# The running state of a segment maximum kept in PSUM by ScalarE

**Profiler page.** The page is one execution under the profiler, slowest core; times in us unless marked ns, Lnnn a source line. Parts: engine busy times, 40 slices in busy tenths (PEclk is TensorE's granted clock), DMA queues, the critical chain, the costliest instruction groups (busy, mean ns, idle before and its releaser), DMA issues. The chain is left out here.

```text
span 5138.4 us, 23833 instructions
## 1 busy us (share of the span) xinstructions
PE 1134.4 (22%) x4119; PEld 728.1 (14%) x4119; DVE 3334.7 (65%) x6972; ACT 435.9 (8%) x1091; POOL 3548.0 (69%) x3661
## 2 busy tenths in 40 slices
PE   4233321116233221006222210007900000000005
PEld 3122211114111110005111100005500000000003
DVE  4777777665444444436345533337579999999997
ACT  4000000002000000004000000005300000000001
POOL 0777777764777777764777777763377777777764
PEclk9555555557555555558555555558955555555557
DMA  4566656653566666655666666654377787777773
GB/s 132 186 208 204 204 202 205 204 190 108 200 214 210 209 212 207 204 194 172 216 201 212 213 214 208 204 183 122 139 225 243 244 243 243 244 244 244 242 225 115
DMA packets 331366, 1039.45 MB, mean 202 GB/s; under 512 B 71129, under 2 KB 132198, under 8 KB 297808
## 3 DMA queue, kind: packets, MB, share of 16 engines
q0 software_dynamic: 206896, 619.92, 40.1%
q1 hardware_dynamic: 124320, 418.01, 22.2%
HBM read 649.96 MB, written 388.11 MB: 202 GB/s over the span
## 5 line engine op out<-in xcount | busy, mean ns | idle before, releaser
L489 POOL DMA_INDIRECT G<-tab,ix x2349 | 2317.9, 987 | 725.8 <-issue 671.0
L519 DVE SCALAR_TENSOR_TENSOR G<-G,pass_lists 128x256 f32<-128x256 f32 x2349 | 1035.2, 477 | 1441.1 <-DMA G<-tab,ix 1440.8
L1503 POOL DMA_INDIRECT kv<-kvtab,dst_ix x936 | 885.9, 947 | 285.1 <-issue 271.7
L611 PE MATMUL tail<-ident,h 128*128 128x128 f32 x294 | 95.4, 427 | 1064.2 <-DVE U L580 1045.2
L1692 PE MATMUL trio<-ident,state 128*128 128x128 f32 x6 | 2.0, 430 | 1313.6 <-DVEq L1714 1313.6
L1552 DVE TENSOR_TENSOR kv<-kv,wide 128x3072 f32<-128x3072 f32 x78 | 261.2, 3349 | 35.7 <-DMA kv<-kvtab,dst_ix 34.4
L1568 DVE TENSOR_REDUCE s<-kv 128x96 f32<-128x3072 f32 x78 | 260.9, 3345 | 0.0
L876 PE MATMUL trio<-hot 128*128 128x196 bf16 x783 | 143.1, 367 | 504.9 <-DVE hot L855 504.9
L1314 POOL DMA_INDIRECT pool<-hist,nix x147 | 138.7, 944 | 114.0 <-DVE nix L1320 82.9
L611 PEld LDWEIGHTS tail<-ident,h 128*128 128x128 f32 x294 | 42.1, 201 | 1170.6 <-issue 1150.3
L594 ACT ACTIVATE hT<-tail 128x256 f32<-128x256 f32 x147 | 56.3, 383 | 1674.5 <-PE tail L611 1674.5
(11 more groups left out here) (350 smaller groups left out, 3547.1 us busy)
## 6 DMA issues: line engine op xcount, KB each, us to landing
hist<-G SPq DMA_DIRECT2D x261, 1152.0 KB, 4.8
G<-tab,ix POOLq DMA_INDIRECT x2349, 3.0
ahist<-state SPq DMA_DIRECT2D x78, 408.0 KB, 4.2
tab<-o SPq DMA_DIRECT2D x147, 128.0 KB, 1.8
kv<-kvtab,dst_ix POOLq DMA_INDIRECT x936, 3.8
h<-tab SPq DMA_DIRECT2D x98, 128.0 KB, 5.1
G<-tab SPq DMA_DIRECT2D x98, 128.0 KB, 2.4
kvtab<-okv SPq DMA_DIRECT2D x49, 256.0 KB, 2.0
```

The costliest lines, as they stand in the source:

```text
L489: g.indirect_dma_start(G[b][:, k, :], None, tab, bass.IndirectOffsetOnAxis(ix[:, b, k:k + 1], 0)).then_inc(s_eg[b].sem, 16)
L519: ins = v.scalar_tensor_tensor(out=G[b][:, k, :], in0=before, scalar=reset[:, at:at + 1], in1=G[b][:, k, :], op0=ALU.add, op1=ALU.max)
L611: t = pe.transpose(self.turned[:, k * P:(k + 1) * P], self.h[:, b, k * P:(k + 1) * P], ident[:, :])
L1503: g.indirect_dma_start(kvs[n % KB][:, k, :], None, kvtab, bass.IndirectOffsetOnAxis(dst_ix[:, at:at + 1], 0)).then_inc(s_kv[n % KB], 16)
```

**Starting point.**

- median of 3 executions: 5135.96 us (5135.08 to 5139.02)
- profiled execution, its own time: 5140.19 us
- its span: 5138.4 us
- GpSimd (POOL) busy: 3548.0 us, 69%
- VectorE (DVE) busy: 3334.7 us, 65%
- TensorE (PE) busy: 1134.4 us, 22%
- ScalarE (ACT) busy: 435.9 us, 8%
- DMA, mean over the span: 202 GB/s

**Computes.**

```python
def _pool_max(h, edge_src, edge_dst):
    pooled = jax.ops.segment_max(h[edge_src], edge_dst, num_segments=N)
    ...
    return jnp.where((cnt > 0)[:, None], pooled, jnp.zeros((), h.dtype))
...
h1 = jax.nn.relu(embeddings @ Wp1.T + bp1)
p1 = _pool_max(h1, edge_src, edge_dst)
x = jax.nn.relu(jnp.concatenate([embeddings, p1], axis=1) @ Wm1.T + bm1)
p2 = _pool_max(x, edge_src, edge_dst)
y2 = jax.nn.relu(jnp.concatenate([x, p2], axis=1) @ Wm2.T + bm2)
x = _layernorm(y2 + x, ln2_g, ln2_b)
p3 = _pool_max(x, edge_src, edge_dst)
...
```

**Patch.** After each step of the chains ScalarE copies the folded rows of chains 0 and 1, and then that of chain 2, from the buffer G into two areas of PSUM. The next folds read the state from there and no longer from the neighbouring row of G. VectorE and ScalarE hand over by two new counts. The evacuation and the product of a layer tile are done one batch later, their place in the order of TensorE and VectorE moves, and in the first pass the two one-hot comparisons change their place among the folds and wait for the state.

```diff
 def max_pass(G, side, tiles, marks=None):
+    state = bank[3][:, 0:2 * D].rearrange("p (c f) -> p c f", c=2)
+    state2 = bank[6][:, D:2 * D]
...
-            chain.link(v.memset(G[UB - 1][:, J - C:J, :], 0.0))
...
-            done = [0] * J
+            v.memset(G[UB - 1][:, J - C:J, :], 0.0).then_inc(c_fold.sem, 2)
             def fold(k):
                 def stage(i, b):
                     n, (j, c) = i * UB + b, divmod(k, C)
+                    step = n * STEPS + j
                     if k == 0:
                         v.wait_ge(s_eg[b].sem, s_eg[b].base + (i * (16 * J) + 16 * J))
-                    if k == C - 1 and n:
-                        v.wait_ge(c_batch.sem, c_batch.of(i, b - 1, UB))
-                    elif j or n:
-                        v.wait_ge(chain.sem, done[k - C if j else k - C + J])
-                    before = G[b][:, k - C, :] if j else G[(b - 1) % UB][:, J - C + c, :]
-                    at = c * (CH // C) + n * STEPS + j
-                    ins = v.scalar_tensor_tensor(out=G[b][:, k, :], in0=before, scalar=reset[:, at:at + 1],
+                    if c != 1:
+                        v.wait_ge(c_state.sem, c_state.base + 2 * step + (2 if c else 1))
+                    at = c * (CH // C) + step
+                    ins = v.scalar_tensor_tensor(out=G[b][:, k, :], in0=state2 if c == 2 else state[:, c, :], scalar=reset[:, at:at + 1],
                                                  in1=G[b][:, k, :], op0=ALU.add, op1=ALU.max)
-                    if k == J - 1:
-                        ins.then_inc(c_batch.sem, 1)
-                    else:
-                        done[k] = chain.inc(ins)
+                    if c:
+                        ins.then_inc(c_fold.sem, 1)
...
             def store(i, b):
-                sp.wait_ge(c_batch.sem, c_batch.of(i, b, UB))
+                sp.wait_ge(c_fold.sem, c_fold.base + 2 + 2 * STEPS * (i * UB + b + 1))
...
         @blk.scalar
         def _(a):
+            def keep_state(step):
+                n, j = divmod(step, STEPS)
+                of = G[n % UB][:, j * C:(j + 1) * C, :]
+                a.wait_ge(c_fold.sem, c_fold.base + 2 * step + 3)
+                a.activation(state, of[:, 0:2, :], ACT.Copy).then_inc(c_state.sem, 1)
+                a.wait_ge(c_fold.sem, c_fold.base + 2 * step + 4)
+                a.activation(state2, of[:, 2, :], ACT.Copy).then_inc(c_state.sem, 1)
+            def keep_step(j):
+                def stage(i, b):
+                    step = (i * UB + b) * STEPS + j
+                    if step < NB * STEPS - 1:
+                        keep_state(step)
+                return stage
             fill, evac = tiles.scalar(a)
-            staged(a, NB, UB, fill + side.scalar(a, evac))
+            keep_state(-1)
+            staged(a, NB, UB, [(0, keep_step(0))] + side.scalar(a, evac) + fill + [(0, keep_step(j)) for j in range(1, STEPS)])
...
 class LayerInput:
-        return [(0, relu, NT)] if self.from_x else [], (0, evac, NT)
+        return [(0, relu, NT)] if self.from_x else [], (1, evac, NT)
...
-        return (0, turn, NT), (0, multiply, NT)
+        return (0, turn, NT), (1, multiply, NT)
...
 class Degrees:
-    KEEP_AT = 4
+    KEEP_AT = 7
...
-        def make(to, key, width):
+        def make(to, key, width, j):
             def stage(i, b):
                 n = i * UB + b
+                v.wait_ge(c_state.sem, c_state.base + 2 * (n * STEPS + j) + 2)
...
-        return {0: [(0, perm)], 2: [(0, make(self.low, self.key_low, self.LOW))],
-                6: [(0, make(self.high, self.key_high, self.HIGH))]} | self.sort.fillers(v, False)
+        fillers = {0: [(0, perm)], 4: [(0, make(self.high, self.key_high, self.HIGH, 1))]} | self.sort.fillers(v, False)
+        fillers[1] = [(0, make(self.low, self.key_low, self.LOW, 0))] + fillers[1]
+        return fillers
...
-        return [(0, self.sort.swap(pe, False)), turn_tile, (0, count), multiply_tile]
+        return [multiply_tile, (0, self.sort.swap(pe, False)), turn_tile, (0, count)]
...
 class Sorting:
-    KEEP_AT = 4
+    KEEP_AT = 7
...
-        return [(0, self.sort.swap(pe, True)), turn_tile, multiply_tile]
+        return [multiply_tile, (0, self.sort.swap(pe, True)), turn_tile]
...
 class Spread:
-        return [turn_tile, multiply_tile]
+        return [multiply_tile, turn_tile]
```

More of the change, by code:

```diff
@@ L206, in gnn_kernel @@
         c_eix, c_taken, c_batch, c_w, c_e = (Count(sem(n)) for n in ("c_eix", "c_taken", "c_batch", "c_w", "c_e"))
+        c_fold, c_state = Count(sem("c_fold")), Count(sem("c_state"))
         s_held = {"vector": sem("s_held_v"), "pool": sem("s_held_p")}
@@ L553, in _ @@
                 def _(a):
+                    def keep_state(step):
[11 more added lines that the diff above has]
+                        return stage
                     fill, evac = tiles.scalar(a)
-                    staged(a, NB, UB, fill + side.scalar(a, evac))
+                    keep_state(-1)
+                    staged(a, NB, UB, [(0, keep_step(0))] + side.scalar(a, evac) + fill + [(0, keep_step(j)) for j in range(1, STEPS)])
             c_eix.close(NB)
-            c_batch.close(NB)
+            c_fold.close(2 * NB * STEPS + 2)
+            c_state.close(2 * NB * STEPS)
             for b in range(UB):
```

**After the run.** Faster: a run takes 1.6% less time than it did.

The changed kernel takes 5052.28 us (5050.14 to 5054.60) against 5135.52 us for the kernel before, measured beside it: a ratio of 0.9837, with a 95% interval of 0.9825 to 0.9849.

The account below looks back on a forecast made before the run. GpSimd's gathers were taken to bound the max passes. Savings of 50 us in two passes and 6 in the third sum to 56, taken as 48 for other VectorE instructions: 5088 us, between 5060 and 5130.

Parts of the forecast that it names:

- What bounds the passes: Three max passes: GpSimd's 2,349 gathers, busy 2317.9 us, set the time; VectorE, ScalarE and the stores only have to keep up.
- Why gathers are slowed: Max passes: folds with two SBUF operands contend with GpSimd; a gather meeting them took 1.26 us against 0.94 undisturbed.
- the term for the third pass: Third max pass: folds cost about 0.008 us per gather, so removing the slowing saves 6 us over 783 gathers.
- the first two passes, 50 us forecast: First two max passes: 1.282 us per gather over 1.25, so 0.032 us each, 50 us for 1,566 gathers.
- The 8 us taken off for other VectorE instructions: Max passes: some of the 56 us sum belongs to VectorE instructions other than folds, so 48 was taken.
- The new loop: Copy, fold, fold, copy through ScalarE: 1.7 us a step, 5.1 a batch, fitting within the 11.3 us of nine gathers.
- The prediction's case for a slower kernel, 5214 us: First two passes: loop and fillers delay stores, GpSimd waits 0.45 us in each of 174 batches; chance of slower 0.12.

**Why the prediction had the side right and the size too small.**

**The main cause.** A fold, the VectorE instruction that takes the maximum of a chain's state and a gathered row, holds up a gather that starts while it runs if both its operands lie in SBUF, and the change takes one of them out of SBUF. With the same ScalarE copies, waits and order, but the state in SBUF (and one weight tile loaded anew, 2.8 us), the kernel took 5132.5 us; with the state in PSUM 5052.3 us, and before 5135.5 us. With the state of one chain in three in PSUM it took 5107.1 us. The later tile products and the new order alone gave 5133.0 us. So the place of the operand is the cause, and the rest of the change is what it takes to put it there. The rest may bring a few us of its own: with all of it but the place, the gathers were busy 10.7 us less than before, out of the 87.4 us of the whole change.

**What bounds the passes: right.** The prediction said that GpSimd's gathers set the time and that the others only have to keep up. The gathers became 87.4 us shorter, the profiled span 87.8 us, and the gathers' idle time stayed (725.8 and 725.5 us).

**Why gathers are slowed: right, though only guessed from a few lines of the timeline.** The prediction took it for contention on SBUF between GpSimd and a fold with two SBUF operands. In the trace before, a gather that finds a fold running 0.13 us after its start is late by the rest of that fold, and 625 such gathers lose 89.1 us in all. So the gather waits for the fold to end; it is not slowed in proportion to the time that it runs beside folds. The Trainium skill, page "SBUF — State Buffer", section "Who interferes with whom", says that a VectorE instruction with two SBUF inputs contends with a GpSimd instruction that reads SBUF, and that one with at most one SBUF input outside the two-port modes does not. The runs agree: in the changed kernel 745 gathers meet a fold and lose 0.7 us.

**What failed: the term for the third pass.** The prediction took 0.008 us per gather, 6 us for the pass, from a stretch of 100 us in which VectorE had little besides folds; the pass gave 25.1 us. The mean of 0.949 us behind that term was misread. It divides 75.93 us, the busy time inside the stretch, by 80 gathers, two of which the edges of the stretch cut: 0.01 us of the first lies inside, and 0.38 of the 1.13 us of the last. With every gather counted whole, the group of gathers from 3000 to 3100 us of the kernel before reads

```profile
L489 POOL DMA_INDIRECT G<-tab,ix x80 | 77.6, 970 | 24.4 <-issue 22.2 <-DMA hist<-G 2.1
```

which is 25 ns over the 945 of an undisturbed gather, or 20 us for 783 gathers. The rest of the miss is the choice of the stretch. The whole pass was busy 772.21 us before, 986 ns a gather, as long as in the other passes. In the quiet stretch the folds run in a row whose start is set by the landing of the gathers, and about one gather in a batch of nine is late: 9 of the 79 that start there, by 1.9 us together. In these lines, from a batch further on, it is late by 0.13 us:

```profile
3247.07 2.46 DVE L519 SCALAR_TENSOR_TENSOR G<-G,pass_lists 128x256 f32<-128x256 f32 x6 [7.60 <-DMA G<-tab,ix]
3248.08 1.08 POOL L489 DMA_INDIRECT G<-tab,ix  x1 [0.30 <-issue]
```

Earlier in the pass VectorE has other work between the folds. From 2700 to 2800 us folds hold up 25 of the 76 gathers that start there, by 4.7 us together, and the mean is 1006 ns:

```profile
L489 POOL DMA_INDIRECT G<-tab,ix x77 | 77.5, 1006 | 23.5 <-issue 21.3 <-DMA hist<-G 2.1
```

What the waiting costs hangs on how the two engines lie to each other in time, and one quiet stretch does not give it.

**What also was too small: the first two passes, 50 us forecast, 62.3 measured** (29.0 and 33.3). The prediction divided a stretch of 200 us by 156 gathers, one of which the edge cut. One gather more or less in such a count is 0.008 us per gather, or 13 us over two passes. Counted whole, the 156 gathers last 983 ns on average, 38 more than an undisturbed one, which gives 60 us:

```profile
L489 POOL DMA_INDIRECT G<-tab,ix x156 | 153.3, 983 | 47.5 <-issue 45.1 <-DMA hist<-G 2.4
```

Over the whole passes the means were 986 and 988 ns. So the two stretches, read rightly, give 60 + 20 - 8 = 72 us and not 48, and most of the gap to the 83 us measured lies in the counting.

**The 8 us taken off for other VectorE instructions: about right in size.** Of the 99.4 us that all gathers exceeded 945 ns by before, 89.1 go with folds; after the change 12.3 us are left. From the whole passes the sum would have been 2317.9 - 2349 x 0.945 = 98 us, or 90 with the 8 taken off, against the 87.4 us by which the gathers became shorter.

**The new loop costs nothing here: right.** The prediction put a step of the loop through ScalarE (copy, fold, fold) at 1.7 us, short enough to hide behind the gathers. The timeline of the changed kernel, in the third pass:

```profile
3149.92 0.88 DVE L519 SCALAR_TENSOR_TENSOR G<-tail,pass_lists,G 128x256 f32<-128x256 f32 x2 [6.96 <-DMA G<-tab,ix]
...
3150.84 0.60 ACT L556 ACTIVATE tail<-G 128x512 f32<-128x512 f32 x1 [7.33 <-DVE G L519]
...
3151.47 0.88 DVE L519 SCALAR_TENSOR_TENSOR G<-tail,pass_lists,G 128x256 f32<-128x256 f32 x2 [0.28 <-ACT tail L556]
...
3153.01 0.88 DVE L519 SCALAR_TENSOR_TENSOR G<-tail,pass_lists,G 128x256 f32<-128x256 f32 x2
```

A step takes 1.55 and then 1.54 us, and VectorE waits 0.28 us for ScalarE only once in this batch. Three steps take 4.6 us of the 11.3 us that nine gathers last, so the loop hides behind them. The prediction's case for a slower kernel, 5214 us, in which the loop and VectorE's other work delay the stores and GpSimd waits for its buffer, did not come: the gathers' idle time is the same as before. ScalarE's busy time grew from 435.9 to 1165.1 us and cost nothing.

**What to carry to other kernels.**

Where GpSimd issues gathers back to back and sets the time, look at the mean of one gather against its shortest: an excess that goes with VectorE instructions on two SBUF tiles can be removed by giving each of them one PSUM operand, even if an idle ScalarE has to copy it there. Size that excess over whole stages, from busy time over count, and not from one stretch, since it hangs on how the two engines lie in time. In a short stretch see that its edges cut no instruction that the count includes: here that turned a mean of 970 ns into 949. Cutting such VectorE instructions into shorter ones need not let GpSimd in: here each fold of 256 columns cut into two of 128 made the kernel 1.4% slower.

**What the runs showed that was not expected.**

A gather's delay is the rest of the fold: with 250 to 300 ns of the fold left the mean excess was 275 ns, nine in ten delayed gathers went on within 10 ns of the end of a fold, and a fold that began after the gather did not lengthen it.

With each fold cut into halves of 128 columns, which start 0.26 us apart, 167 of 704 delayed gathers waited for the end of a later half, which cost 90.2 us; whole folds did so with 4 of 447. Why is open.

A fold is no slower with an operand in PSUM: 478 and 475 ns on average, against 477 with both in SBUF.
